# Output projection operands per token tile, another order of the first steps, and a three-block tail with its own buffers

**Profile.** One profiled execution on the slowest core, in us unless ns is written; L12 is line 12 of the kernel. 1 busy time (PEld: TensorE's weight loads), 2 busy tenths in 40 slices (PEclk: granted clock), 3 DMA queues, 4 the chain that ended last, 5 costly groups with the idle time before them and its releaser, 6 DMA issues.

```text
span 902.0 us, 26360 instructions
## 1 busy us (share of the span) xinstructions
PE 825.0 (91%) x10496; PEld 687.0 (76%) x10496; DVE 675.4 (75%) x1006; ACT 550.6 (61%) x1129; POOL 615.3 (68%) x559
## 2 busy tenths in 40 slices
PE   4879999999999999999999999999999999998645
PEld 3768887787888778888888788888778788877534
DVE  4698787788878778887777788778778887877412
ACT  5646566656755666676566657755665676554333
POOL 3588778667667776766777677667766766767330
PEclk9989999999999999999999999999999999999877
DMA  8344443344344334444433344444334444443111
GB/s 241 109 129 133 141 125 116 107 153 149 130 143 146 101 105 132 151 130 143 145 116 115 107 151 143 134 143 134 107 102 144 151 128 144 125 115 105 62 60 48
DMA packets 59173, 114.21 MB, mean 127 GB/s; under 512 B 16000, under 2 KB 32896, under 8 KB 59136
## 3 DMA queue, kind: packets, MB, share of 16 engines
q1 hardware_dynamic: 59136, 113.70, 41.2%
HBM read 54.93 MB, written 33.55 MB: 98 GB/s over the span
## 4 chain that ended last, share of the span: by engine, by line
PE 56%; POOL 17%; issue 13%; ACT 8%; DVE 3%; DMA 1%; POOLq 0%; ACTq 0%; SPq 0%; DVEq 0%
PE ps L1031 21%; POOL oT_lo L461 8%; PE ps L977 7%; PE ps L1002 7%; PE ps L922 4%; PE ps L1044 4%; ACT h_ffn L601 4%; PE ps L960 4%; PE ps L988 3%; POOL x1b L478 3%; PE ps L946 3%; PE ps L1058 2%; ACT oT_hi L555 2%; POOL prob L453 2%; POOL rstd L445 1%
## 5 line engine op out<-in xcount | busy, mean ns | idle before, releaser
L642 ACT ACTIVATE g_parts<-ps,b_col 64x128 fp32r<-64x128 f32 x64 | 23.3, 363 | 188.1 <-PE ps L1002 187.3
L601 ACT ACTIVATE h_ffn<-s_ffn,b_col,w_col 128x256 f32<-128x256 f32 x256 | 132.8, 591 | 2.9
L453 POOL TENSOR_TENSOR prob<-prob,p_rsum 128x512 f32<-128x512 f32 x64 | 66.8, 1064 | 85.9 <-DVE p_rsum L795 85.9
L461 POOL TENSOR_TENSOR oT_lo<-o_heads,oT_hi 128x1024 fp32r<-128x1024 f32 x32 | 76.8, 2400 | 59.3 <-ACT oT_hi L555 59.3
L1031 PE MATMUL ps<-wo_hi,oT_hi 128*128 128x512 f32 x256 | 74.2, 412 | 36.7 <-POOL oT_lo L461 36.7
L1031 PEld LDWEIGHTS ps<-wo_hi,oT_hi 128*128 128x128 f32 x256 | 46.6, 192 | 58.0 <-issue 29.7
L419 POOL TENSOR_TENSOR k_col<-k_col,bk_col 128x1024 f32<-128x1024 f32 x32 | 77.3, 2415 | 15.6 <-DVE k_col L738 15.6
L822 DVE TENSOR_TENSOR x<-ps,x_res 128x512 f32<-128x512 f32 x64 | 44.3, 691 | 54.5 <-PE ps L1031 54.5
L738 DVE STREAM_TRANSPOSE k_col<-ps 128x512 f32<-128x512 f32 x64 | 64.3, 1080 | 24.9 <-PE ps L1016 24.8
L419 POOL TENSOR_TENSOR q_col<-q_col,bq_col 128x1024 f32<-128x1024 f32 x32 | 77.3, 2414 | 1.3 <-DVE q_col L738 1.3
L419 POOL TENSOR_TENSOR v_col<-v_col,bv_col 128x1024 f32<-128x1024 f32 x32 | 77.3, 2417 | 0.0
(11 more groups left out here) (115 smaller groups left out, 2123.1 us busy)
## 6 DMA issues: line engine op xcount, KB each, us to landing
x_tok<-in_L_attn_x_dram SPq DMA_DIRECT2D x32, 512.0 KB, 4.1
k_diag<-k_col SPq DMA_DIRECT2D x128, 128.0 KB, 2.4
x_res<-in_L_attn_x_dram SPq DMA_DIRECT2D x32, 512.0 KB, 4.8
o_dram<-o_quad SPq DMA_DIRECT2D x32, 512.0 KB, 2.7
o_heads<-o_dram SPq DMA_DIRECT2D x128, 128.0 KB, 3.0
out_dram<-out_tok SPq DMA_DIRECT2D x32, 512.0 KB, 3.4
p_diag<-pT SPq DMA_DIRECT2D x256, 32.0 KB, 1.9
h_ffn<-in_L_attn_Wq_dram SPq DMA_DIRECT2D x1, 1024.0 KB, 9.3
```

The lines of the kernel that those rows point to most:

```text
L453: nc.gpsimd.tensor_tensor(prob[:, t], prob[:, t], p_rsum[:, t, :].unsqueeze(2).to_broadcast([P, QUAD * R, H]), ALU.mult).then_inc(p_ready, 1)
L461: nc.gpsimd.tensor_tensor(by_quadrant(oT[LO]), o_heads[:, :, :, :, :].rearrange("p q c t d -> p q (c t) d"), by_quadrant(oT[HI]).bitcast(F ...
L601: last = nc.scalar.activation(h_ffn[:, n, :], s_ffn[:, :], ACT.Relu, bias=b1_col[:, n:n + 1], scale=w1_col[:, n:n + 1])
```

**Timings so far.**

| | before |
|---|---|
| time, median of 3 (us) | 907.27 (906.16 to 907.96) |
| time of the profiled execution (us) | 903.74 |
| its span (us) | 902.0 |
| mean granted PE clock | 0.977 |
| PE, PEld busy (us) | 825.0, 687.0 |
| DVE, ACT, POOL busy (us) | 675.4, 550.6, 615.3 |

**Computes.**

```python
def _layernorm(x, axis=-1, eps=1e-05):
    m = jnp.mean(x, axis=axis, keepdims=True)
    v = jnp.var(x, axis=axis, keepdims=True)
    return (x - m) / jnp.sqrt(v + eps)
...
    q = x @ Wq + bq
    kv_latent = x @ Wdown + bdown
    kv = kv_latent @ Wup + bup
    q = q.reshape(B, T, H, Dh)
    kv = kv.reshape(B, T, H, 2 * Dh)
    k, v = jnp.split(kv, 2, axis=-1)
    q = apply_rope(q)
    k = apply_rope(k)
    att = jnp.einsum('bthd,btgd->bthg', q, k) / jnp.sqrt(jnp.float32(Dh))
    att = jax.nn.softmax(att, axis=-1)
    out = jnp.einsum('bthg,btgd->bthd', att, v)
    out = out.reshape(B, T, D)
    return out @ Wout + bout
...
    s = jnp.einsum('btd,dm->btm', x, Win) + bin_
    h = jax.nn.relu(s[..., None] * W1 + b1)
    g = jnp.einsum('btmh,mh->btm', h, W2) + b2
    out = jnp.einsum('btm,md->btd', g, Wout) + bout
...
    x = x + _L0_attn_ref(_layernorm(x, axis=-1), ...)
    x = x + _L0_ffn_ref(_layernorm(x, axis=-1), ...)
```

**Patch.** In every step, the high and the low part of the output projection's operand are written as one instruction for each of the two token tiles, where one instruction wrote both tiles, and `out_product` waits for its own tile. In the first step, DVE takes the statistics of the first block with bn_stats and applies them to one tile, ACT applies them to the other; the q products come ahead of the v products, `latent(1)` moves into the first step, and step 1 has an order of its own on PE and DVE; two of the four parts of weights that DVE and ACT prepared in step 1 are prepared by DVE in step 2. Some DMAs of step 1 are issued by ACT. The last three blocks d, e, f run in a tail of their own. There the last block's head outputs are turned by DVE and PE instead of passing through DRAM, the work on hidden units is shared by ACT and DVE, and the last block has buffers of its own, which lie in tensors that are no longer in use.

```diff
-    TAIL = 2
+    TAIL = 3
...
+        last_o = q_col[:, :, :, :].rearrange("p t j h -> p t (j h)").rearrange("p t (h d) -> p t h d", d=DH)
+        last_x1 = xn
+        last_xn2 = x_tok[0]
+        last_out = x_tok[1]
+        last_s = v_rows[:, 0].rearrange("p q r d -> p (q r d)")[:, 0:TOK]
+        last_h = k_diag[:, :, :, :, :].rearrange("p r t j g -> p (r t j g)").rearrange("p (i n) -> p i n", n=TOK)
+        last_g = lat[0][:, :].rearrange("p (t n) -> p t n", t=TILES)
...
+        def probs_to_diagonal(eng, columns):
+
+            for c in columns:
+                for odd in range(2):
+                    rows = slice(32 * c + H * odd, 32 * c + H * odd + H)
+                    eng.dma_start(p_diag[rows, c, odd].rearrange("p t q r h -> p (t q r h)"),
+                                  pT[rows, odd].rearrange("p t q r h -> p (t q r h)")).then_inc(pdiag_in, 16)
...
+            def first_step():
+                table_columns(0)
+                sp.wait_ge(diag_zeroed, 2)
+                step(0, 0)
+                table_columns(1)
...
             def outputs_lo(b):
 
                 wait_block(pool, o_in, 16 * QUAD, b)
-                wait_block(pool, oT_hi, 1, b)
-                nc.gpsimd.tensor_tensor(by_quadrant(oT[LO]), o_heads[:, :, :, :, :].rearrange("p q c t d -> p q (c t) d"),
-                                        by_quadrant(oT[HI]).bitcast(F32), ALU.subtract).then_inc(oT_split, 1)
+                for t in range(TILES):
+                    pool.wait_ge(oT_hi, b * 2 + (t + 1))
+                    nc.gpsimd.tensor_tensor(of_tile(oT[LO], t), o_heads[:, :, :, t, :], of_tile(oT[HI], t).bitcast(F32),
+                                            ALU.subtract).then_inc(oT_split, 1)
...
             def first_step():
+                ln1_center(1)
+                ln1_factors(1)
                 pool.wait_ge(bias_cols, 3)
                 add_bias(0, k_turned, k_col, bk_col, k_ready)
-                ln1_center(1)
-                ln1_factors(1)
                 add_bias(0, q_turned, q_col, bq_col, q_ready)
+                ln1_center(2)
                 add_v_bias(0)
-                ln1_center(2)
...
                 wait_block(act, y_done, TILES, b - 1)
-                nc.scalar.copy(by_quadrant(oT[HI]),
-                               o_heads[:, :, :, :, :].rearrange("p q c t d -> p q (c t) d")).then_inc(oT_hi, 1)
+                for t in range(TILES):
+                    nc.scalar.copy(of_tile(oT[HI], t), o_heads[:, :, :, t, :]).then_inc(oT_hi, 1)
...
+            def ln1_of_first_block():
+
+                act.wait_ge(ln1_shift, 1)
+                nc.scalar.activation(xn[:, 0, :], x_tok[0][:, 0, :], ACT.Identity, bias=shift1[:, 0:1],
+                                     scale=rstd1[:, 0:1]).then_inc(xn_ready, 1)
...
+                if at(s, 1):
+                    wait_block(act, p_turned, TILES, 0)
+                    probs_to_diagonal(act, range(C // 2, C))
...
+            def tail(d, e, f):
+
+                ln2_apply(d, 1)
+                copy_hi(d, x2T_done, x2T[HI], x2T_hi, BANK_OT)
+                exps(f, 0)
+                exps(f, 1)
+                outputs_hi(e)
+                ffn_input_biased(d)
+                wait_block(act, p_turned, TILES, f)
+                probs_to_diagonal(act, range(C // 2, C))
+                relus(d, 0)
+                relus(d, 1)
+                wait_block(act, y_done, TILES, e)
+                for t in range(TILES):
+                    act.wait_ge(tail_oT_done, t + 1)
+                    nc.scalar.copy(oT[HI][:, :, t].rearrange("p c q j -> p c (q j)"),
+                                   ps[:, BANK_O * t, :].rearrange("p (c n) -> p c n", c=KC)).then_inc(oT_hi, 1)
+                ln2_apply(e, 0)
+                copy_hi(e, x2T_done, x2T[HI], x2T_hi, BANK_O)
+                wait_block(act, ln2_shift, 1, f)
+                for t in range(TILES):
+                    nc.scalar.activation(last_xn2[:, t, :], last_x1[:, t, :], ACT.Identity, bias=shift2[:, t:t + 1],
+                                         scale=rstd2[:, t:t + 1]).then_inc(xn2_ready, 1)
+                g_high(d)
                 ffn_input_biased(e)
+                copy_hi(f, x2T_done, x2T[HI], x2T_hi, BANK_S)
                 relus(e, 0)
-                relus(e, 1)
-                ln2_apply(f, f % 2)
-                copy_hi(f, x2T_done, x2T[HI], x2T_hi, BANK_OT)
+                ffn_input_biased(f, last_s)
+                relus(f, 0, last_h, last_s)
                 g_high(e)
-                ffn_input_biased(f)
-                relus(f, 0)
-                relus(f, 1)
-                g_high(f)
-
-
-            ln1_sums(0, 0)
-            weights_high(0, W_D)
-            ln1_square_sums(0, 0)
-            ln1_apply(0, 0)
-            weights_high(W_D, W_V)
+                g_high(f, last_g, BANK_O)
+                act.wait_ge(out_summed, TILES * f + 2)
+                act.dma_start(out_blocks[f][:, 1, :], last_out[:, 1, :]).then_inc(stored[1], 16)
+
+
+            weights_high(0, W_V)
+            ln1_of_first_block()
             copy_hi(0, xT_done, xT[HI], xT_hi, BANK_XT)
...
+            def ln1_stats_of_first_block():
+
+                dve.wait_ge(x_in[0], 16)
+                for t in range(TILES):
+                    nc.vector.bn_stats(stats2[:, t, :], x_tok[0][:, t, :]).then_inc(ln1_sum, 1)
+                for t in range(TILES):
+                    dve.wait_ge(ln1_sum, t + 1)
+                    nc.vector.bn_aggr(mean_var2[:, t, :], stats2[:, t, :]).then_inc(ln1_squares, 1)
+
+            def ln1_apply_of_first_block():
+
+                dve.wait_ge(ln1_shift, 1)
+                nc.vector.tensor_scalar(xn[:, 1, :], x_tok[0][:, 1, :], rstd1[:, 1:2], shift1[:, 1:2],
+                                        ALU.mult, ALU.add).then_inc(xn_ready, 1)
+
             def first_step():
                 latent_lo(0)
                 bias_columns()
                 turn(0, k_done, k_col, BANK_XT, k_turned)
-                turn_v(0)
                 turn(0, q_done, q_col, BANK_S, q_turned)
                 split_lo(1, xT_hi, xT[HI], xT[LO], xT_split, BANK_XT)
+                turn_v(0)
+                latent_lo(1)
+
+            def step_one():
+
+                center_scores(0)
+                sum_exps(0)
+                invert_sums(0)
+                turn(1, k_done, k_col, BANK_XT, k_turned)
+                turn_probs(0)
+                turn_v_rows(0)
+                turn_v(1)
+                turn(1, q_done, q_col, BANK_S, q_turned)
+                split_lo(2, xT_hi, xT[HI], xT[LO], xT_split, BANK_XT)
+                weights_low(W_Q, W_O)
...
-                if at(s, 1):
-                    weights_low(W_Q, W_2)
+                if at(s, 2):
+                    weights_low(W_O, W_2)
...
+            def relus_rest(b, n_block, h_sb, s_sb):
+
+                wait_block(dve, s_ready, 1, b)
+                if h_sb is h_ffn:
+                    wait_block(dve, g_done, TILES, b - 1)
+                for n in range(HALF_I // 2, HALF_I):
+                    nc.vector.tensor_scalar(h_sb[:, n, :], s_sb[:, :], w1_col[:, n:n + 1], b1_col[:, n:n + 1],
+                                            ALU.mult, ALU.add).then_inc(tail_h_raw, 1)
+                dve.wait_ge(tail_h_raw, HALF_I // 2 * (n_block + 1))
+                rest = h_sb[:, HALF_I // 2:HALF_I, :]
+                nc.vector.tensor_scalar_max(rest, rest, 0.0).then_inc(tail_h_rest, 1)
...
+            def tail(d, e, f):
+
+                center_scores(f)
+                x2T_lo_half(d, 0, BANK_OT)
+                sum_exps(f)
+                invert_sums(f)
+                x2T_lo_half(d, 1, BANK_OT)
+                turn_probs_half(f, 0)
+                wait_block(dve, o_in, 16 * QUAD, e)
+                wait_half(oT_hi, e, 0)
+                nc.vector.tensor_tensor(of_tile(oT[LO], 0), o_heads[:, :, :, 0, :], of_tile(oT[HI], 0).bitcast(F32),
+                                        ALU.subtract).then_inc(tail_oT0_split, 1)
+                turn_probs_half(f, 1)
+                turn_v_rows(f)
+                wait_block(dve, xb_ready, 1, e)
+                wait_block(dve, x1b_ready, 1, d)
+                wait_block(dve, xn2_ready, TILES, d)
+                add_x1_half(e, 0, x1)
+                ln2_stats_half(e, 0, x1)
+                add_x1_half(e, 1, x1)
+                for t in range(TILES):
+                    wait_half(o_done, f, t)
+                    nc.vector.transpose(last_o[:, t], ps[:, BANK_O + t, :].rearrange("p (j h) -> p h j", h=H)
+                                        ).then_inc(tail_o_turned, 1)
+                for t in range(TILES):
+                    wait_half(oT_hi, f, t)
+                    nc.vector.tensor_tensor(oT[LO][:, :, t].rearrange("p c q j -> p c (q j)"),
+                                            ps[:, BANK_O * t, :].rearrange("p (c n) -> p c n", c=KC),
```

(138 more changed lines are left out.)

120 lines of the change are left out of this document (79 added, 41 removed).

**Predicted.** The prediction took PE to bound the kernel, idling once a step before the output projection. From 907.3 us it took 23 for the steps, 20 for the tail and 5 for the start: 859 us, range 848 to 872.

**Outcome.** The edit saved 6.2% of the run time.

| | before | after |
|---|---|---|
| time, median of 4 (us) | 907.16 | 849.90 (848.84 to 853.71) |
| span of the profiled execution (us) | 902.0 | 847.0 |
| mean granted PE clock | 0.977 | 0.996 |
| PE busy (us) | 825.0 | 809.3 |

The ratio of the times is 0.9377, with a 95% interval of 0.9346 to 0.9407: 57 us less.

What follows compares the result with a forecast made beforehand.

Steps and rivals of the forecast that it cites:

- the term of the start: At the start: the waits of 3.10 and 2.44 us are filled by the new orders; 5 us off.
- The sum halved both parts: Middle step: halved, first high part ends near 477.45, first low part near 478.7, a microsecond before PE is free.
- its term for the tail: Tail: last projection begins near 853 instead of 866.10, what follows is partly shorter, partly fuller; 20 us off.
- The risk: PE without idle time gets a lower clock: a tenth less over the middle 700 us adds some 75 us; given little.
- The term of the waits: Steps, before the output projection: PE's whole wait for POOL's low parts goes, 29 x 0.8 = 23 us.

**Why the prediction was right, and where a term was wrong.**

The forecast was 859 us with a range of 848 to 872; measured were 849.9 us. The main cause of the outcome was foreseen: TensorE stood idle once in each step, before the output projection, until GpSimd had written the low part of both token tiles. With only the split per tile put into the kernel before, the time fell from 907 to 870.6 us, which is most of the 57 us that the whole change gave, and 29.6 us of it came from the 28 middle steps (728.6 to 698.9 us). The size of that term was too small, and the term of the start came out near for a reason that was not the forecast's.

1. *TensorE bounds the kernel, the wait goes wholly, and no other engine stands close behind.* Right. In 28 middle steps of the changed kernel TensorE is busy 698.77 us of 698.85, and it waits for nobody.

2. *The wait is worth the idle time shown, 29 times 0.8 us, 23 us.* This is the step that failed. A step fell from 26.02 to 24.96 us, by 1.06 us, so 28 steps gave 29.7 us. These are the matmuls around the wait in one step of the kernel before:

```profile
479.10 0.39 PE L1016 MATMUL ps<-wv_lo,lat_v_hi 128*128 128x512 f32 x1
479.33 0.40 PE L1016 MATMUL ps<-wv_hi,lat_v_lo 128*128 128x512 f32 x1
480.54 1.19 PE L1031 MATMUL ps<-wo_hi,oT_hi 128*128 128x512 f32 x4 [0.82 <-POOL oT_lo L461]
```

The profile counted 0.82 us of idle time from the modelled end of the last matmul before the wait, 0.40 us after its start at 479.33. Without a wait the next one starts 0.23 us after it, while it is still under way. So TensorE lost the time from 479.56 to 480.54, 0.98 us, and the first four matmuls after the wait then took 1.19 us in place of 1.08 us. This makes 1.09 us by the rows of one step. The run in which the parts are split but TensorE waits for both tests it directly: the wait shows 0.49 us and costs 0.77 us a step, and the rest appears as 7.9 us more busy time over 28 steps. The Trainium skill ("TensorE: Matmul & The Clock Gate", Step-by-step: what each phase is for) states that the drain of one matmul overlaps the fill of the next, so that a stream of matmuls costs less each than one that stands by itself. The trace agrees: 0.23 us from start to start, 0.39 us for each by the profile's modelled ends.

3. *Both halves of the split shorten the path.* The sum halved both parts. In the middle only GpSimd's matters: with ScalarE's high part still in one piece, the 28 steps took 699.3 us against 698.9 us. It counts only where TensorE waits for both tiles: with both parts split and such a wait, the 28 steps took 720.5 us against 728.6 us in the kernel before.

4. *There are 29 such waits of 0.8 us.* The count was right: 28 lie in the middle steps and one, of 0.7 us, in the start. The old tail waits for the same operand twice, and the forecast left these 6.16 and 7.45 us to its term for the tail. The split alone made them 4.64 and 6.30 us and the tail 3.2 us shorter, so a part of the tail's term belongs to the split. It also took 1.0 us off the start, which is within the spread of the starts of kernels with the same first steps.

5. *The tail gives 20 us, the last projection starting at 853 us.* The sum was right, 20.0 us, its parts less so. The last projection was to start 13 us earlier, and the other 7 us were to come from what follows it. By the time from the last scores it started 16.1 us earlier (36.2 to 20.1 us, which is 850.0 on the clock of the kernel before), and what follows became only 3.9 us shorter (35.9 to 32.0 us), so two errors cancelled. The forecast's reason was the turn of the last block's outputs on the chip. Sending them through DRAM again lengthened the tail by 10.4 us in the profiled executions and cost some 8 us by the ratios of the times. Another 2 to 3 us belong to the split. The rest, 7 us by the profiled executions and 10 us by the times, is the other order and the packing of three blocks, which no run separates. TensorE's granted clock in the tail also rose from 0.79 to 0.93. One part was wrong: the forecast let two engines on the hidden units shorten the end, and with ScalarE alone the time is 850.3 us, so this gives nothing.

6. *The start gives 5 us, because two waits of 3.10 and 2.44 us are filled.* The size was about right (5.3 us in the profiled execution; 4.3 us between the means of the four kernels with the old first steps and the four with the new), but the reason was not, so the match is luck. The two waits did shrink, and new ones of 2.26, 1.53 and 1.64 us took their place. TensorE's idle time in the start was 22.0 us before and 21.7 us after. What shrank was its busy time, 79.3 to 74.3 us. By the means of the four and four kernels, busy time fell by 3.4 us and idle time by 0.9 us. In the kernel before, TensorE was busy 1.24 us of the 4.4 us ahead of the head outputs, and then ran those and the next latent product at half the clock. An earlier stretch had the same: after 1.51 us busy between 28 and 32 us the granted clock was 0.62 between 32 and 36 us. In the changed kernel no stretch of the start has less than 1.00. The first fence is the kernel before, the second the kernel after:

```profile
44.00:48.40 4.40, 1.24 (x9) 0.88 (x9) 4.37 (x7) 1.07 (x2) 4.23 (x2) 1.00 0.27 62
48.40:52.00 3.60, 3.59 (x81) 3.21 (x89) 3.60 (x3) 1.98 (x6) 3.60 (x3) 0.54 0.57 126
...
55.80:58.50 2.70, 2.68 (x12) 2.68 (x13) 2.55 (x4) 0.63 (x1) 2.54 (x4) 0.50 0.42 127
```

```profile
40.00:44.00 4.00, 3.56 (x20) 2.83 (x19) 3.97 (x6) 1.72 (x6) 1.25 (x1) 1.00 0.36 83
44.00:48.00 4.00, 2.45 (x115) 2.23 (x118) 4.00 (x4) 0.58 (x2) 3.29 (x2) 1.00 0.52 118
```

The granted clock of 0.54 and 0.50 is the lower of TensorE's two levels (1.2 GHz against 2.4). The head outputs took 3.44 us there and 1.96 us in the changed kernel. The changed kernel's idle time is about as long in sum, and its start keeps a clock of 1.00. What kept the clock up there was not isolated in a run.

7. *The risk: with no idle time left the clock falls.* It did not. The granted clock of the 28 steps is 1.00 before and after, with TensorE busy 97% and then 100% of them.

The forecast was 9 us too high. The term of the waits accounts for 6.7 us of it by the middle steps alone (29.7 against 23), the two ends fell by 25.3 us against 25 forecast, and the rest is the difference between the times (57.3 us) and the spans (55.0 us), which is within the measurement's interval.

**What to carry to other kernels.**

A wait in a stream of matmuls costs more than the idle time before it: take it from the start of the last matmul before it plus the usual distance from start to start, and add what the first matmuls after it take longer. Where a producer writes both tiles of an operand and the consumer takes them one by one, give each its own instruction and signal, and split first the engine that writes last: here its split alone gave all but 0.4 us of the 29.6 us of the middle. Count each place where the waited-for line occurs, the first and last steps too, and judge a shorter wait at the ends by the matmuls' granted clock as well as by the sum of the idle time.

**What the runs showed of the hardware.**

In the tail of the changed kernel VectorE's first block of hidden units took 3.42 us and the second 1.38 us, with four equal instructions each. In the first block the first instruction started at 831.34 and took 0.41 us. GpSimd's addition over two SBUF operands began at 831.50 and ended at 833.96. VectorE's second instruction started at 831.66, took 2.45 us and ended at 834.11, 0.15 us after the addition. All the others took 0.40 to 0.41 us. The second row below is that instruction by itself, and the first row has all four:

```profile
831.34 3.42 DVE L1043 TENSOR_SCALAR h_ffn<-s_ffn,w_col,b_col 128x256 f32<-128x256 f32 x4
...
831.66 2.45 DVE L1043 TENSOR_SCALAR h_ffn<-s_ffn,w_col,b_col 128x256 f32<-128x256 f32 x1
...
831.50 2.46 POOL L537 TENSOR_TENSOR x1b<-xn,bo_row 128x1024 f32<-128x1024 f32 x1 [7.50 <-DVE out_tok L937]
...
835.40 1.38 DVE L1043 TENSOR_SCALAR k_diag<-v_rows,w_col,b_col 128x256 f32<-128x256 f32 x4
```

Something like it stands at the start: VectorE's application of the layer norm to one tile took 1.98 us (7.54 to 9.52) while GpSimd's memset ran (7.43 to 9.23).

```profile
7.43 1.80 POOL L589 MEMSET k_diag<- 128x2048 f32 x1
7.54 1.98 DVE L952 TENSOR_SCALAR xn<-x_tok,rstd,shift 128x512 f32<-128x512 f32 x1 [1.24 <-POOL shift L505]
```

The Trainium skill ("SBUF — State Buffer", Who interferes with whom) states that VectorE's tensor_scalar can run in a mode that takes the port pair which it shares with GpSimd, and that whichever of the two comes first holds it for its whole instruction while the other stands still. The two pairs of rows agree with that: in both GpSimd's instruction starts first (831.50 before 831.66, 7.43 before 7.54), and VectorE's ends just after GpSimd's. No run here moved either instruction to test it. VectorE had the second half of that block's units ready only at 835.5 us, and TensorE stood idle 2.53 us for it; this may be why sharing the hidden units gave nothing, which is not shown.
